# Sixteen V products of a transpose loop, issued in another order

**Trace summary.** One profiled execution on the slowest core, in us unless ns is written; L12 is line 12 of the kernel. 1 busy time (PEld: TensorE's weight loads), 2 busy tenths in 40 slices (PEclk: granted clock), 3 DMA queues, 4 the chain that ended last, 5 costly groups with the idle time before them and its releaser, 6 DMA issues.

```text
span 482.2 us, 6477 instructions
## 1 busy us (share of the span) xinstructions
PE 428.0 (89%) x2222; PEld 366.1 (76%) x2222; DVE 374.4 (78%) x615; ACT 218.7 (45%) x304; POOL 115.1 (24%) x148
## 2 busy tenths in 40 slices
PE   0399996997999999993199999999999999999994
PEld 0254444664787777772099999999999999999994
DVE  5879996762579999997899967885894895886750
ACT  1546767864788888883135214214312411511200
POOL 1216100003469998898400000000000000000000
PEclk9999998999999999998589999999999999999999
DMA  8950300124248888887000030020002003003003
GB/s 337 413 239 1 73 1 0 34 67 132 65 75 170 160 167 169 146 165 149 1 1 0 1 130 2 2 106 24 0 16 114 0 0 130 0 0 130 0 0 130
DMA packets 14439, 40.44 MB, mean 84 GB/s; under 512 B 1363, under 2 KB 8150, under 8 KB 14294
## 3 DMA queue, kind: packets, MB, share of 16 engines
q0 software_dynamic: 8400, 15.34, 16.9%
q1 hardware_dynamic: 6022, 24.89, 13.3%
HBM read 30.79 MB, written 9.44 MB: 83 GB/s over the span
## 4 chain that ended last, share of the span: by engine, by line
PE 67%; DVE 9%; ACT 8%; DMA 6%; POOL 4%; issue 3%; SPq 1%; DVEq 1%; POOLq 0%; ACTq 0%
PE psum L897 47%; PE psum L760 10%; DMA xn<-x 3%; PE psum L738 2%; DVE scratch L1060 2%; DMA table_ring<-inverse 2%; ACT scratch L583 2%; PE psum L870 2%; PE psum L745 2%; ACT scratch L577 2%; PE psum L724 2%; ACT psum L574 2%; DMA value<-x 1%; DVE stats L1094 1%; DVE value L1086 1%
## 5 line engine op out<-in xcount | busy, mean ns | idle before, releaser
L897 PE MATMUL psum<-v_ring,u_w 128*128 128x384 f32 x1260 | 226.5, 342 | 0.0
L897 PEld LDWEIGHTS psum<-v_ring,u_w 128*128 128x128 f32 x1260 | 226.3, 188 | 0.0
L673 ACT ACTIVATE v_ring<-v_buf 128x768 fp32r<-128x768 f32 x35 | 29.6, 846 | 102.4 <-PE psum L897 94.6
L824 PE MATMUL psum<-wq_sb,scratch 128*128 128x256 f32 x288 | 72.8, 383 | 1.3 <-ACT scratch L583 1.3
L824 PEld LDWEIGHTS psum<-wq_sb,scratch 128*128 128x128 f32 x288 | 49.4, 190 | 13.8 <-ACT scratch L583 1.3
L760 PE MATMUL psum<-xn,scratch 128*128 128x512 f32 x104 | 48.1, 623 | 2.1 <-DVE scratch L947 2.1
L1172 DVE TENSOR_TENSOR v_ring<-v_buf,v_ring 128x768 fp32r<-128x768 f32 x35 | 33.4, 953 | 21.2 <-ACT v_ring L673 21.2
L760 PEld LDWEIGHTS psum<-xn,scratch 128*128 128x128 f32 x104 | 20.6, 200 | 27.7 <-issue 25.1
L980 DVE TENSOR_REDUCE ext<-scratch 128x1 f32<-128x1536 f32 x24 | 40.1, 1742 | 0.0
L680 ACT ACTIVATE odd_b<-psum 128x384 f32<-128x384 f32 x24 | 11.8, 491 | 58.7 <-PE psum L897 58.7
L1060 DVE TENSOR_TENSOR scratch<-scratch,psum 128x768 f32<-128x768 f32 x24 | 22.8, 951 | 18.4 <-ACT scratch L577 13.8
(11 more groups left out here) (124 smaller groups left out, 581.5 us busy)
## 6 DMA issues: line engine op xcount, KB each, us to landing
xn<-x SPq DMA_DIRECT2D x12, 768.0 KB, 11.8
out<-value SPq DMA_DIRECT2D x6, 1536.0 KB, 5.2
value<-x POOLq DMA_DIRECT2D x21, 384.0 KB, 5.6
table_ring<-inverse POOLq DMA_DIRECT2D x24, 288.0 KB, 5.4
region_w<-wconv SPq DMA_DIRECT2D x6, 384.0 KB, 3.2
region_w<-forward SPq DMA_DIRECT2D x1, 1728.0 KB, 19.7
scratch<-x SPq DMA_DIRECT2D x3, 384.0 KB, 4.7
scratch<-wvT SPq DMA_DIRECT2D x1, 256.0 KB, 11.2
```

What stands on the lines that cost most here:

```text
L673: act.activation(split_part(p, 0), transformed(p), ACT.Copy).then_inc(s_hi, 1)
L824: pe.matmul(query_ps[:, d], fq[:, j, a, d * P:(d + 1) * P], wq_sb[:, a, :], start=a == 0, stop=False)
L897: last = pe.matmul(product(p, m).rearrange("p t w -> p (t w)"), u_w[:, n, p, wl, m * P:(m + 1) * P], v_ring[:, p % VS, vl, :, n // 3, n % ...
```

**Timings so far.**

| what | us |
|---|---|
| median of 3 runs (lowest to highest) | 483.86 (482.51 to 484.12) |
| the profiled execution, its own time | 483.96 |
| its span | 482.2 |
| TensorE busy (89% of the span) | 428.0 |
| VectorE busy (78%) | 374.4 |
| ScalarE busy (45%) | 218.7 |
| last transposes of the loop (L724) begin | 107.46 |
| last sums of the loop (L745) end | 111.06 |
| one copy of a V half on ScalarE (L536), mean | 0.686 |

**Reference program.**

```python
def _gn(v, G=32, eps=1e-5): ...                       # group norm

def _freq_filter(x_chw, filter_type):
    a = jnp.abs(x)
    mn = a.min(axis=(1, 2), keepdims=True)
    ptp = a.max(axis=(1, 2), keepdims=True) - mn
    q = jnp.floor(255.0 * (a - mn) / ptp)
    f = jnp.fft.fftshift(jnp.fft.fft2(q), axes=(-2, -1))
    ...                                               # keeps or drops a 4 x 4 block of frequencies
    return jnp.abs(jnp.fft.ifft2(...))

def _L0_conv_ref(fuse, Wq, bq, Wk, bk, Wv, bv):
    FQ = _freq_filter(fuse[0], 'high_pass')
    fuse_Query = _conv1x1(FQ, Wq, bq)
    ...                                               # mask from maxima of fuse_Query
    fuse_Value = _conv1x1(fuse, Wv, bv)
    return fuse_Value + fuse_Value * mask

x = x + _L0_conv_ref(_gn(x), Wq, bq, Wk, bk, Wv, bv)
x = x + _L1_conv_ref(_gn(x), weight_matrix)           # 3 x 3 convolution
```

**Patch.** The eight halves of the loop are numbered 0 to 7 and their products 0 to 15. Before, half 0 stood ahead of the first transposes and half g behind the sums of pair g, for g from 1 to 7. Now products 0 to 3 (halves 0 and 1) stand ahead of the waits before the loop, products 4 and 5 (half 2) between the transposes of pairs 0 and 1, products 6 and 7 in pair 1, one product in each of pairs 2 to 7, and products 14 and 15 in pair 8. The copies on ScalarE follow a list of their own; a half without a place in the list is copied behind the loop.

```diff
-VPAIRS = tuple(range(2 * (CHUNKS - 1 - VLEAD)))
+VHALVES = 2 * (CHUNKS - 1 - VLEAD)
+VTERMS = {1: (6, 7), 2: (8,), 3: (9,), 4: (10,), 5: (11,), 6: (12,), 7: (13,), 8: (14, 15)}
+VCOPIES = {1: 0, 2: 1, 3: 2, 4: 3, 6: 4, 8: 5}
...
             for g in range(PAIRS):
                 levels(g)
-                v_copy_of_pair(g - 2)
-            v_copy_of_pair(PAIRS - 2)
-            v_copy_of_pair(PAIRS - 1)
+                if g in VCOPIES:
+                    v_copy_in_loop(VCOPIES[g])
+            for h in range(len(VCOPIES), VHALVES):
+                v_copy_in_loop(h)
...
             def transposes(g):
-                if g == 0:
-                    v_of_pair(0)
                 pe.wait_ge(s_quant, 2 * g + 2)
...
                     sums(2 * g - 2, 0, start=g == 1)
                     sums(2 * g - 1, 1)
-                    v_of_pair(g)
...
+            def v_loop_term(n):
+                h, k = n // HALVES, n % HALVES
+                c, m = VLEAD + h // 2, h % 2
+                if k == 0:
                     pe.wait_ge(s_vout, 2 * VLEAD + h - 3)
...
+                last = pe.matmul(v_loop_ps[h % 4], wv_sb[:, k, m * P:(m + 1) * P],
+                                 xn[:, k, c * CHUNK:(c + 1) * CHUNK], start=k == 0, stop=k == HALVES - 1)
+                if k == HALVES - 1:
                     last.then_inc(s_v, 1)
...
+            for n in range(4):
+                v_loop_term(n)
             pe.wait_ge(s_vout, 2 * (VLEAD - 1 - (VLEAD - 1) % VBANKS) + 2)
             pe.wait_ge(s_ident, 1)
             pe.wait_ge(s_fwd, 16)
-            for g in range(PAIRS):
+            transposes(0)
+            for n in range(4, 6):
+                v_loop_term(n)
+            for g in range(1, PAIRS):
                 transposes(g)
+                for n in VTERMS[g]:
+                    v_loop_term(n)
             sums(CHUNKS - 2, 0)
             sums(CHUNKS - 1, 1, stop=True)
```

More of the change, by code:

```diff
@@ L556, in _, with v_copy_in_loop @@
             act.wait_ge(s_qz, 2)
[L558 to L561, removed]
+            def v_copy_in_loop(h):
+                v_copy(VLEAD + h // 2, h % 2, v_loop_ps[h % 4])
             for g in range(PAIRS):
                 levels(g)
-                v_copy_of_pair(g - 2)
-            v_copy_of_pair(PAIRS - 2)
-            v_copy_of_pair(PAIRS - 1)
+                if g in VCOPIES:
+                    v_copy_in_loop(VCOPIES[g])
+            for h in range(len(VCOPIES), VHALVES):
+                v_copy_in_loop(h)
             def squares(i, j):
@@ L729, in transposes @@
                     sums(2 * g - 1, 1)
-                    v_of_pair(g)
-            def v_of_pair(g):
-                if g in VPAIRS:
-                    h = VPAIRS.index(g)
+            def v_loop_term(n):
+                h, k = n // HALVES, n % HALVES
+                c, m = VLEAD + h // 2, h % 2
+                if k == 0:
                     pe.wait_ge(s_vout, 2 * VLEAD + h - 3)
[L736 to L739, removed]
+                last = pe.matmul(v_loop_ps[h % 4], wv_sb[:, k, m * P:(m + 1) * P],
+                                 xn[:, k, c * CHUNK:(c + 1) * CHUNK], start=k == 0, stop=k == HALVES - 1)
+                if k == HALVES - 1:
                     last.then_inc(s_v, 1)
```

**After the run.** Faster: a run takes 0.93% less time than it did.

The changed kernel took 479.45 us (median of 8 runs, 478.42 to 481.04) against 483.99 us of the kernel before on the same chip; the ratio is 0.9907 with an interval of 0.9886 to 0.9928. The profiled execution took 480.84 us, its span is 479.0 us (482.2 before). The eight runs fall in two groups, four at 478.4 to 478.6 and four at 480.3 to 481.0; the trace is of one in the upper group.

A forecast was written before the change was run, and what follows sets the result against it. TensorE was taken to bound the loop: last transposes near 102.3 instead of 107.46, plus 4.35 us, end the sums near 106.7 instead of 111.06, about 4.3 us less, all reaching the end: 479.6 us, likely 478.7 to 481.2.

The forecast's parts named there:

- Three halves fit around the first transposes at no cost: Before the second transposes: halves 0 and 1 run 74.93 to about 78.4, half 2 about 79.65 to 81.4, in TensorE's holes.
- A pair with one product takes 2.63 us on TensorE, with VectorE and ScalarE close behind: Loop pairs: TensorE 1.77 + 0.86 = 2.63 us, VectorE 2.74, ScalarE 2.37, or 3.06 with a V copy.
- the way to the other side: Loop: thinner pairs stay at 3.49 us, end adds 0.75 us, 484.6 us; chance within 0.3% 0.07, slower 0.03.
- The two products behind the last transposes cost less than they weigh: Loop's end: 4.35 us behind the last transposes instead of 3.6, as half 7 covers VectorE's last copies.
- About 4.3 us less at the end of the sums, and all of it reaches the end: Loop's end: sums end near 106.7 instead of 111.06, about 4.3 us less; later work only waits for them.

The follow-up runs named there:

- the one with its front kept: Changed kernel with halves 0 to 2 still around the first transposes, the other five whole in pairs 1 to 5, none in pairs 6 to 8: 482.38 us.

**Why the prediction was right.**

It said 479.6 us, and 479.45 were measured. The main cause is the one it named: TensorE sets the pace of this loop, and the change takes V products out of the part that it sets and puts them into time in which it stood idle. (A V half is two products, 1.72 us of TensorE; a pair is one turn of the loop, with its transposes and sums; the lead is the V halves ahead of the loop.) At full clock the stretch from the lead's end to the last sums took 34.84 us in the old order (the kernel before, with its idle time at the front filled by products of constants) and 30.66 us in the new one: 4.18 us less. With the two extra halves at the front put back and the rest of the change left in, it took 34.06 us. So the front is 3.40 us of it, and the other 0.78 us is the half that moved behind the last transposes: it takes 1.72 us out of the pairs and lengthens the end by 0.93.

- **Three halves fit around the first transposes at no cost: right.** The second transposes begin 6.77 us behind the lead in both kernels. With the two extra halves put back behind them, the loop took 3.40 us longer and the kernel 482.46 us.
- **A pair with one product takes 2.63 us on TensorE, with VectorE and ScalarE close behind: right.** Six pairs took 15.80 us. So the way to the other side that the prediction named, thinner pairs held at the old 3.49 us by the levels, the rounding and the copies, did not come. The 2.74 us that it added up for VectorE were no bound: in those six pairs VectorE was busy 15.06 us, 2.51 us a pair, as its rows overlap by some hundredths of a microsecond each.
- **The two products behind the last transposes cost less than they weigh: right.** 1.72 us of work lengthened the end by 0.93 us, as it fills the time in which TensorE waited there for VectorE's last copies. The prediction had 0.75 us: it took the old end as 3.6 us, from 107.46, where the timeline first shows the last transposes, while the chain of waits, from which its 4.35 us for the new end are added up, has them from 107.62, 3.44 us before the sums end.
- **The gain needs both halves of the change.** This the prediction only implied. With the three halves up front, but the other five whole in pairs 1 to 5, the loop took 32.96 us and the kernel 482.38 us: 1.88 of the 4.18 us. Pairs without a product took 2.42 us instead of 1.77, as TensorE waited there for VectorE. One product in each pair leaves no pair without work.
- **About 4.3 us less at the end of the sums, and all of it reaches the end: wrong in both parts in the trace, by errors of opposite sign.** At full clock the 4.18 us bear the forecast out. But in the two traces the sums ended 36.12 - 30.66 = 5.46 us sooner behind the lead. The extra 1.28 us are TensorE's clock: in the kernel before, the granted clock was 0.50 (its 1.2 GHz level) around the second transposes, after idle time; with that idle time filled by products of constants the same stretch ran at 1.00 and the loop ended 1.28 us sooner with no V product moved. And 1.71 us were lost again behind the sums, where the granted clock of the changed kernel fell to 0.50 from 109.2 to 112.4, and chunk 17's products, the V products behind the loop, took 5.15 us instead of 3.45. With the idle time around there filled in the changed kernel, they took 3.45 us. That the median came within 0.2 us of the forecast is in part luck, as the forecast had no term for the clock.

The Trainium skill ("TensorE: Matmul & The Clock Gate", section "What's actually happening") says that the slow clock is the default and activity releases it; the two traces with filled idle time agree, but the kernel with the front undone kept the full clock over the same idle time. The prediction never looked at the granted clock, though the 1.87 us of the second transposes, against 0.89 in other pairs, stood among its rows.

How much of the median's 4.54 us is the clock stays open. The changed kernel's times lie in two groups about 2 us apart, which is near the 1.71 us of one such stretch, and with the idle time behind the sums filled none of four runs lay near the upper one. That fits, but only one run of each kernel has a trace. The lowest of the eight times of each kernel differ by 482.51 - 478.42 = 4.09 us, near the 4.18 us that the new order gives at full clock; that fits too, and no trace shows those runs.

**What to carry to other kernels.**

Where one engine sets the pace of a loop, look for its idle time before the loop gets going and move work there whose inputs are ready. Then spread what is left so that no iteration is so thin that another engine sets it: here the same work in whole halves gave back 2.30 of the 4.18 us. And put some of it behind the last iteration's start, where the engine would wait for its neighbour anyhow.

**What the runs showed of the hardware.**

The half-rate stretches around this loop came behind idle time of TensorE, but the same idle time did not always bring one. The kernel before and the one with the front undone wait alike at the front (busy 3.02 us of 6.77, the longest wait 1.89 us); in the trace of the first the granted clock fell to 0.50 behind it, in that of the second it stayed at 1.00. Behind the sums TensorE waits 0.51 and 0.97 us in all five traces in which nothing fills that time. The clock fell there in three of them, those of the changed kernel, of the one with its front kept and of the kernel before with its front filled, and stayed at 1.00 in the kernel before and with the front undone. So it fell behind the sums in just the traces whose front was busy. Why was not tested, and one trace of each kernel is too few to call it a rule.

Such a stretch lasted some 3 us and cost 1.28 to 1.71 us here. At both places where the idle time was filled with products of constants the trace shows full clock, but as one unfilled trace kept it too, one trace each does not prove that the filling did it. In the kernel before with its front filled a stretch stood behind the sums instead, and that trace's span, 482.4 us against 482.2, did not get shorter.
